# Another order of work for the graph phases, with written-out sequences for the first five and the last four turns

## The chip, the cores and the metric

The kernel runs on one core of a Trainium2 chip. A core has five engines that run side by side, each through its own list of instructions in order: TensorE (PE, with its weight loads as PEld), VectorE (DVE), ScalarE (ACT), GpSimd (POOL) and SyncE (SP, which here only issues transfers). They meet at semaphores. Nothing is reordered on an engine: an instruction that waits holds up all that stands behind it. The metric is the device time of one execution in microseconds (us); lower is better.

## The reference, cut to what matters

Thirty-two graphs of 256 nodes with 128 features go through four residual layers:

```python
x = x + gnn(layernorm(x), adj)          # messages over adj, divided by the degree, relu
x = x + ffn(layernorm(x))               # soft slices, a two-way state-space scan over the 64 slices, and back
x = x + attention(layernorm(x), adj)    # leaky logits, masked by adj, softmax over nodes, elu
x = x + recurrence(layernorm(x))        # gates i, g, o; 256 steps, one after the other
```

The second layer forms logits of 8 heads x 64 slices per node, a softmax, the weighted mean of the nodes per slice ("states"), a projection of the states to z, x, B, C and dt, a short convolution, a scan forwards and backwards with decays `exp(dt * A)`, a gate, an RMS norm, an output projection, and the way back to the nodes with the same softmax weights. The first three layers work on each graph by itself. The recurrence runs along the nodes, for all graphs together, and so begins when the last graph is through.

## The kernel before, in words

`prepare` loads and folds the weights. `graphs` runs the first three layers on 16 pairs of graphs. `recurrence` runs the fourth. The change touches `graphs` alone, and of it only the order.

`graphs` is a software pipeline written by hand. The work on one pair is cut into phases: `gnn` (first layer), `slc` (slices: logits, softmax, pooled states, and the transposes of the softmax weights, "shares"), `hyd` with `dt` and `gate` (the state-space part), and `att` (third layer). In turn k the phases work on different pairs: `gnn` on pair k, `slc` on k-1, `hyd`, `dt` and `gate` on k-2, `att` on k-3 (`LAG`). A stage with a `+` in its name is done one turn later still. `ORDER` lists the stages of a turn for each engine. An engine goes through its list in each turn, and each stage waits for what it needs by semaphore. `run` does one turn; `turns` runs the first turns written out, the middle ones in a loop of the engine's own, and the last ones written out again. In the first and last turns the same list is gone through, and stages of pairs that don't exist are skipped.

Stages that the text below names, with their lines in this kernel:

- on PE: `slc.statesT` (L1271, from `states`), `hyd.project_bc` (L1358 and L1381, the projection to B, C and dt, the first work on a pair's states), `hyd.project_x0` to `x3` and `gate.project0` to `3` (L1358), `slc.logits` (L1320), `dt.turn` (L1388, a transpose of dt * A), `att.bilinear` (L1475), `att.values0` and `1` (L1483), `att.logits0` and `1` (L1494), `gnn.messages0` and `1` (L1303), `att.weights` (L1504), `hyd.y` (L1423), `att.out` (L1514), `hyd.out` (L1440), `hyd.squares` (L1431), `hyd.token_rows` (L1454), `hyd.add` (L1463).
- on DVE: the chain of small steps on dt that ends in `dt.sum` (L805) and `dt.a` (L810), `hyd.activate_bc` (L817, writes `bT` and `cT`), `hyd.scan_bw` and `hyd.scan_fw` (L842), `att.minus_max` (L920), `hyd.mix_fw` (L853), `hyd.mix` (L858), `hyd.gated` (L863).
- on POOL: `dt.starts_bw` and `dt.starts_fw` (L1212, write `seed`), the shares (L1191), `hyd.diag`, `hyd.mix_bw`, `hyd.mix_diag` (L1218, L1227, L1233).
- on SP: `dt.decay_out` (L560) stores the decays of a pair to HBM, `dt.decay_in` (L567) waits for that and reads them back broadcast to all partitions into `dec`; L542 and L547 load the adjacency for `gnn` and `att`, 512 KB each; L552 stores the result of a pair.

One chain crosses all engines once a turn: `project_bc` -> the dt chain on DVE -> `dt.turn` -> decays on ACT -> out to HBM and back -> the two scans -> `mix` -> `hyd.y` on PE -> `gated` on DVE -> `hyd.out` -> `token_rows` -> `hyd.add`, and behind it in PE's list the next pair's `statesT` and `project_bc`.

Of the kernel before, what the change touches and what calls it, by code (L numbers as in the profile page):

```python
# [85 lines left out]
def started(i):  # L86
# [67 lines left out]
        hyd.out+ hyd.squares+ slc.pooled1+ hyd.token_rows+ slc.states+ hyd.add+ slc.statesT+ slc.sharesT0+
        hyd.project_bc hyd.project_x0 slc.sharesT1+ hyd.project_x1 slc.sharesT2+ slc.sharesT3+ hyd.project_x2
        slc.norm att.norm hyd.project_x3 slc.logits0 att.bilinear dt.turn gnn.norm slc.logits1 att.values0
        att.values1 att.logits0 gate.project0 gnn.hidden0 slc.logits2 gnn.hidden1 hyd.cb att.logits1 slc.logits3
# [3 lines left out]
        hyd.transpose+ att.exp1+ att.weights0+ att.weights1+ slc.logits3+ hyd.gated+ hyd.out+ slc.pooled0+
        slc.pooled1+ att.elu+ hyd.spread0+ hyd.spread1+ slc.statesT+ hyd.conv_bc slc.sharesT0+ dt.exp
        slc.sharesT1+ slc.sharesT2+ slc.sharesT3+ slc.norm att.norm hyd.activate_bc gnn.adjacency hyd.conv_x
        dt.decay att.bilinear gnn.norm slc.logits0 att.values0 att.values1 hyd.activate_x att.logits0
        gnn.hidden0 slc.logits1 gnn.hidden1 hyd.cb att.exp0 att.logits1 slc.logits2 gate.z""",
    "vector": """
        att.negative+ slc.inverse3+ gnn.degree1+ gnn.inverse1+ gnn.scale1+ gnn.mixed1+ hyd.squares+ gnn.add+
        gnn.stats att.elu+ att.add+ slc.norms+ slc.inverse_norms+ slc.states+ slc.stats slc.moments slc.var
        gnn.moments gnn.var hyd.add+ slc.rows att.stats gnn.rows att.moments dt.raw att.var dt.neg hyd.tap_bc1
        dt.den dt.inv dt.s dt.s2 dt.series0 att.rows dt.series1 hyd.tap_bc0 dt.series2 dt.series3 att.mask  # L170
# [1682 lines left out]
```

How the kernel before makes its waits and increments, by code:

```python
            @block.sync  # L324
            def _(sp):
                for dst, src in loads[0::2]:
                    sp.dma_start(dst, src).then_inc(loaded, 16)
                sp.wait_ge(zeroed, 1)
                sp.dma_start(a_1[:, F - 1:F], t_in["a_1"]).then_inc(loaded, 16)
                sp.dma_start(X_tiles[:, 0:TP, :], x_rows[:, 0:TP, :]).then_inc(first_x_loaded, 16)
# [1 line left out]
            @block.gpsimd  # L332
            def _(pool):
                nc.gpsimd.memset(a_1[:], 0.0).then_inc(zeroed, 1)
                nc.gpsimd.memset(row_gnn[:, 0:F], 0.0)
                nc.gpsimd.memset(last_row[:, 0:F - 1], 0.0)
                nc.gpsimd.memset(last_row[:, F - 1:F], 1.0)
                nc.gpsimd.memset(w["ones"][:], 1.0)
                nc.gpsimd.memset(w["root"][:], -0.5).then_inc(zeroed, 1)
                pool.wait_ge(loaded, all_loaded)
                nc.gpsimd.tensor_scalar(w["v_near"][:], raw_v[:], F16_MAX, -F16_MAX, ALU.min, ALU.max).then_inc(split, 1)
                pool.wait_ge(split, 1)
                for part in range(3):
                    nc.gpsimd.tensor_copy(w["v"][:, part, :], raw_v[:]).then_inc(split, 1)
                    if part < 2:
                        pool.wait_ge(split, 2 * part + 2)
                        nc.gpsimd.tensor_tensor(raw_v[:], raw_v[:], w["v"][:, part, :], ALU.subtract).then_inc(split, 1)
                        pool.wait_ge(split, 2 * part + 3)
```

## Time and profile before

| | us |
|---|---|
| median of 3 runs (lowest, highest) | 1291.24 (1288.67, 1291.62) |
| the profiled execution's own time | 1290.61 |
| its span, first to last instruction | 1288.8 |
| `graphs`, from the first adjacency cast to the last add on DVE | 41.3 to 834.1 |
| recurrence | 834.1 to 1288.8 |

Busy over the whole span: PE 85%, DVE 73%, ACT 42%, POOL 26%. These are means over two very different parts. In `graphs`, from pair to pair, the same turn repeats every 45.8 us. In the recurrence a short chain over PE, ACT and DVE repeats 256 times. The profile is read here stage by stage: the windows give the busy time of each engine between two times, the timeline gives the rows of one turn, and a row that ends in square brackets tells how long its engine had been idle before it, and for whom.

### The profile page before, as it was taken

How to read it: one execution, taken by the hardware profiler on the slowest of the kernel's cores; microseconds unless marked ns; L12 is line 12 of the kernel's file. 1: busy time of each engine (PE TensorE's matmuls, PEld its weight loads, DVE VectorE, ACT ScalarE, POOL GpSimd, SP SyncE). 2: the span in 40 equal slices, each digit the busy share in tenths (PEclk: the TensorE clock that was granted, in tenths of full speed). 3: DMA queues.
4: the chain of work that ended last, by engine and by line, in shares of the span. 5: the costliest groups of instructions: out<-in, count | busy, mean ns of one | idle time of the engine just before them, and what ended most of it. 6: DMA issues, size and time to landing. Idle time of an engine off the chain costs nothing. (4 is left out here: it accounts for less than half of the span.)

```text
span 1288.8 us, 33809 instructions
## 1 busy us (share of the span) xinstructions
...
## 2 busy tenths in 40 slices
...
DMA packets 55878, 48.31 MB, mean 37 GB/s; under 512 B 6391, under 2 KB 50683, under 8 KB 55836
## 3 DMA queue, kind: packets, MB, share of 16 engines
q1 hardware_dynamic: 49940, 39.64, 10.7%
...
q14 instruction: 21, 0.17, 0.0%
...
## 5 line engine op out<-in xcount | busy, mean ns | idle before, releaser
L1786 PEld LDWEIGHTS bank<-h_parts,v_rec 128*128 128x128 bf16 x2304 | 75.1, 96 | 177.7 <-DVE h_parts L1661 177.6
L1786 PE MATMUL bank<-h_parts,v_rec 128*128 128x32 f16 x2304 | 100.1, 178 | 89.5 <-DVE h_parts L1661 89.3
L1770 PE MATMUL bank<-v_rec 128*128 128x384 bf16 x759 | 165.5, 327 | 0.0
L1358 PE MATMUL bank<-statesT,w_in 128*128 128x128 f32 x1152 | 153.2, 278 | 4.7 <-ACT statesT L988 4.7
L1358 PEld LDWEIGHTS bank<-statesT,w_in 128*128 128x128 f32 x1152 | 142.0, 193 | 16.9 <-issue 9.5
L1733 POOL TENSOR_TENSOR rstd<-var,root 128x1 f32<-128x1 f32 x64 | 34.6, 540 | 398.1 <-DVE var L1628 398.1
L1706 ACT ACTIVATE factor<-bank 128x32 f32<-128x32 f32 x256 | 51.1, 200 | 203.5 <-PE bank L1791 203.5
L1655 DVE TENSOR_TENSOR_SCAN cell<-factor,addend 128x64 f32<-128x64 f32 x256 | 74.8, 292 | 73.8 <-ACT addend L1708 61.2
L1191 POOL TENSOR_TENSOR shares<-expo,ssum 128x512 f32<-128x512 f32 x64 | 71.9, 1125 | 190.3 <-DVE ssum L704 190.3
L1661 DVE TENSOR_TENSOR h_parts<-o_gate,tanh_c 128x32 f16<-128x32 f32 x256 | 49.2, 192 | 76.1 <-ACT tanh_c L1712 76.1
L1762 PE MATMUL bank<-rowsT,u_rec 128*128 128x128 f32 x384 | 91.4, 322 | 0.4 <-ACT rowsT L1700 0.4
L1712 ACT ACTIVATE tanh_c<-cell 128x32 f32<-128x32 f32 x256 | 58.8, 230 | 69.2 <-DVE cell L1655 69.2
L1770 PEld LDWEIGHTS bank<-v_rec 128*128 128x128 bf16 x759 | 70.0, 98 | 19.0 <-issue 0.3
L1320 PE MATMUL bank<-w_logits,rowsT_slc 128*128 128x512 f32 x128 | 67.1, 606 | 0.8 <-ACT rowsT_slc L988 0.7
L1329 PE MATMUL bank<-shares,rows_slc 128*128 128x512 f32 x128 | 61.9, 606 | 4.8 <-POOL shares L1191 4.8
L1017 ACT ACTIVATE expo<-expo 128x512 f32<-128x512 f32 x64 | 40.4, 631 | 53.6 <-DVE expo L687 53.6
L1463 PE MATMUL bank<-spread,sharesT 128*128 128x128 f32 x512 | 60.7, 277 | 1.4 <-ACT spread L1107 1.4
L1791 PE MATMUL bank<-h_parts,v_near 128*128 128x32 f16 x768 | 61.6, 181 | 0.0
L1440 PE MATMUL bank<-gated,w_out 128*128 128x128 f32 x512 | 59.9, 275 | 1.0 <-DVE gated L863 1.0
L1762 PEld LDWEIGHTS bank<-rowsT,u_rec 128*128 128x128 f32 x384 | 58.1, 192 | 3.5 <-ACT rowsT L1700 0.7
L1463 PEld LDWEIGHTS bank<-spread,sharesT 128*128 128x128 f32 x512 | 58.5, 192 | 1.7 <-ACT spread L1107 1.7
L1440 PEld LDWEIGHTS bank<-gated,w_out 128*128 128x128 f32 x512 | 58.5, 192 | 1.1 <-issue 1.1
...
## 6 DMA issues: line engine op xcount, KB each, us to landing
...
adj_a<-in_adj SPq DMA_DIRECT2D x16, 512.0 KB, 3.7
adj_t<-in_adj SPq DMA_DIRECT2D x16, 512.0 KB, 4.4
...
```

What stands on the lines that cost most here:

```text
L1191: Q.tensor_tensor(heads(shares[:, n, :]), heads(expo[:, n % 2, :]), broadcast(ssum[:, 1, n, :], 2, G), ALU.mult).then_inc(*s["slc_pool"].g ...
L1320: T.matmul(bank[3 - n % 2][:, :], rowsT["slc"][:, n * 128:(n + 1) * 128], pairs[:, :, ::-1] if n // 2 else pairs, start=True, stop=True).t ...
L1329: last = T.matmul(bank[3 - b][:, :], rows["slc"][:, 2 * b + k, :], shares[:, 2 * b + k, :], start=(k == 0), stop=(k == 1))
L1358: last = T.matmul(psum[:, (j % KT) * 128:(j % KT + 1) * 128], w["in"][:, k, j * 128:(j + 1) * 128], statesT[:, k, :], start=(k == 0), stop ...
L1440: last = T.matmul(bank[4][:, m * 128:(m + 1) * 128], w["out"][:, k, m * 128:(m + 1) * 128], gated[:, k, :], start=(k == 0), stop=(k == KT ...
L1463: last = T.matmul(bank[4][:, n * 128:(n + 1) * 128], sharesT[:, m, n * 128:(n + 1) * 128], spread[:, n // 2, m, :], start=(m == 0), stop=( ...
L1655: V.tensor_tensor_scan(out=cell[:].rearrange("p b e -> p (b e)"), data0=factor[:].rearrange("p b e -> p (b e)"), data1=addend[:].rearrange ...
L1712: S.activation(tanh_c[:], cell[:, :, 1], ACT.Tanh).then_inc(*rec.give(f"tanh_c{k}"))
L1762: last = T.matmul(gates[q % 2][g][:, 0:C], w["u"][:, g * F:(g + 1) * F], rowsT[:, q % 2, :], start=True, stop=False, skip_group_check=True)
L1770: T.matmul(bank[6][:, C:4 * C], w["v"][:, 0, 0:F], w["v"][:, n, :], start=True, stop=True)
L1786: T.matmul(gates[q % 2][g][:, k * B:(k + 1) * B], w["v"][:, share, g * F:(g + 1) * F], h_parts[:, 0, :], start=False, stop=True, skip_grou ...
L1791: T.matmul(gates[q % 2][g][:, k * B:(k + 1) * B], w["v_near"][:, g * F:(g + 1) * F], h_parts[:, 1, :], start=False, stop=True, skip_group_ ...
```

## The change

`ORDER` is replaced: another order within the steady turn, with more stages marked `+`. The loop now begins at turn 5 and ends at turn 15 on every engine (`LAST` is the largest lag over all engines, 4). What comes ahead of the loop and behind it is no longer the same list with stages skipped: `FIRST_TURNS` and `LAST_TURNS` name for each engine a sequence of phases, and `turns` takes from each phase its next stage, in the phase's own order. So phases are merged freely, but no stage overtakes another of its own phase. No instruction is added to or taken from the work.

```diff
 ORDER = {engine: [...]
     "sync": """
-        gnn.stats att.stats dt.decay_out dt.decay_in att.add""",
+        dt.decay_out+ gnn.stats dt.decay_in+ att.add+ att.stats""",
...
+LAST = max(LAG[phase] + late for table in ORDER.values() for phase, _, late in table)
+FIRST_TURNS = {
...
+    "tensor": """
+        gnn*5 slc*3 gnn*2 slc gnn slc gnn slc gnn slc*4 hyd slc*2 hyd slc*2 hyd slc gnn slc hyd*2 slc gnn dt slc
...
+LAST_TURNS = {
...
+    "tensor": """
+        gnn gate*2 att gate*2 slc att gnn hyd att hyd slc hyd gnn hyd slc hyd slc*2 hyd slc*2 gate slc*2 hyd*2
...
 def turns(eng, engine, stages):
 
-    last = max(LAG[phase] + late for phase, _, late in ORDER[engine])
-    for k in range(last + 1):
-        run(engine, stages, k)
-    with eng.Fori(last + 1, NP) as k:
-        run(engine, stages, k)
-    for k in range(NP, NP + last):
-        run(engine, stages, k)
+    loop = LAST + 1
+    of_pair = {phase: [stage for late in (0, 1) for p, stage, l in ORDER[engine] if p == phase and l == late] for phase in LAG}
+    begun = dict.fromkeys(LAG, 0)
+
+    def advance(words):
+        for word in words.split():
+            phase, _, n = word.partition("*")
+            for _ in range(int(n or 1)):
+                i, k = divmod(begun[phase], len(of_pair[phase]))
+                stages[phase, of_pair[phase][k]](i)
+                begun[phase] += 1
+
+    advance(FIRST_TURNS[engine])
+    with eng.Fori(loop, NP) as k:
+        run(engine, stages, k)
+    for phase in LAG:
+        begun[phase] += (NP - loop) * len(of_pair[phase])
+    advance(LAST_TURNS[engine])
```

In the rows below, lines of the changed kernel are 59 higher than those of the same instruction before (58 in SP's loop of turns). Waits and counters between the instructions are left out.

Place 1, PE in the steady turn, from `att.bilinear` on. Before:

```order
L1475 MATMUL bank7<-rowsT_att,w_bilinear 128x512
L1388 MATMUL bank6<-consts,dtv 16x128
L1271 MATMUL bank0<-consts,rows_gnn 128x128 x4
L1320 MATMUL bank2<-w_logits,rowsT_slc 128x512
L1483 MATMUL bank1<-w_att,rowsT_att 128x256 x2
L1483 MATMUL bank7<-w_att,rowsT_att 128x256 x2
L1494 MATMUL bank1<-rowsT_att,bil 128x256 x2
L1358 MATMUL bank4<-statesT,w_in 128x128 x4
```

The same place in the changed kernel:

```order
L1534 MATMUL bank7<-rowsT_att,w_bilinear 128x512
L1542 MATMUL bank1<-w_att,rowsT_att 128x256 x2
L1330 MATMUL bank0<-consts,rows_gnn 128x128 x4
L1447 MATMUL bank6<-consts,dtv 16x128
L1379 MATMUL bank3<-w_logits,rowsT_slc 128x512
L1542 MATMUL bank7<-w_att,rowsT_att 128x256 x2
L1553 MATMUL bank1<-rowsT_att,bil 128x256 x2
```

`dt.turn` (from `dtv`) now stands behind a second logits matmul, `att.values0` (into bank1) and `gnn.norm`, and four other groups stand between `values0` and `att.logits0` (bank1 again), where before there was only `values1`.

Place 2, the decay chain. SP in the steady turn, before:

```order
L542 DMA adj_a<-in_adj 128x4x256
L547 DMA adj_t<-in_adj 128x4x256
L560 DMA decay_scratch<-decay_row 16x2x64
L567 DMA dec<-decay_scratch 64x1044
L552 DMA x_scratch<-X 128x2x128
```

SP in the changed kernel:

```order
L619 DMA decay_scratch<-decay_row 16x2x64
L601 DMA adj_a<-in_adj 128x4x256
L626 DMA dec<-decay_scratch 64x1044
L611 DMA x_scratch<-X 128x2x128
L606 DMA adj_t<-in_adj 128x4x256
```

An adjacency load of 512 KB now goes out between the store of the decays and their way back (two issues of `dec` and two of `x_scratch` in each). DVE in the same turn, around `dt.a`, before:

```order
L798 SCALAR_TENSOR_TENSOR dtv<-dtv 128x16
L805 SCALAR_TENSOR_TENSOR dtv<-dtv 128x16
L810 TENSOR_TENSOR dtv<-dtv,neg_A 128x16
L817 SCALAR_TENSOR_TENSOR bT<-th,cx 64x128
L817 SCALAR_TENSOR_TENSOR cT<-th,cx 64x128
L676 TENSOR_REDUCE smax<-bank3 128x8
```

DVE in the changed kernel:

```order
L876 SCALAR_TENSOR_TENSOR bT<-th,cx 64x128
L876 SCALAR_TENSOR_TENSOR cT<-th,cx 64x128
L851 SCALAR_TENSOR_TENSOR dtv<-dtv 128x16
L735 TENSOR_REDUCE smax<-bank3 128x8
L952 TENSOR_SCALAR mask<-adj_t 128x1024
L857 SCALAR_TENSOR_TENSOR dtv<-dtv 128x16
L746 TENSOR_TENSOR expo<-bank3,smax 128x512
L864 SCALAR_TENSOR_TENSOR dtv<-dtv 128x16
L735 TENSOR_REDUCE smax<-bank2 128x8
L869 TENSOR_TENSOR dtv<-dtv,neg_A 128x16
```

`dt.a` (the row with `neg_A`) is now behind `activate_bc`, two of the maxima of the logits and the subtraction of the first.

Place 3, PE behind the loop, the last pair's `hyd` part. Before (from `gate.project2` on):

```order
L1358 MATMUL bank<-statesT,w_in 128x128 x8
L1271 MATMUL bank<-consts,xs 128x128 x4
L1504 MATMUL bank<-consts,e_t 128x128 x4
L1423 MATMUL bank<-mix,xtok 64x64 x16
L1514 MATMUL bank<-vals,attT 128x128 x8
L1440 MATMUL bank<-gated,w_out 128x128 x16
L1431 MATMUL bank<-ones,sq_sum 128x1 x2
L1454 MATMUL bank<-w_fin,outT 64x128 x16
L1463 MATMUL bank<-spread,sharesT 128x128 x16
```

The changed kernel there:

```order
L1553 MATMUL bank<-rowsT_att,bil 128x256 x2
L1482 MATMUL bank<-mix,xtok 64x64 x16
L1563 MATMUL bank<-consts,e_t 128x128 x4
L1499 MATMUL bank<-gated,w_out 128x128 x16
L1563 MATMUL bank<-consts,e_t 128x128 x4
L1490 MATMUL bank<-ones,sq_sum 128x1 x2
L1513 MATMUL bank<-w_fin,outT 64x128 x16
L1573 MATMUL bank<-vals,attT 128x128 x8
L1522 MATMUL bank<-spread,sharesT 128x128 x16
```

`att.out` of the pair before (from `vals,attT`) no longer stands between `hyd.y` and `hyd.out`; it stands between `token_rows` and `hyd.add`.

## Rows read from the trace of the kernel before

**Rows 1.** Windows of `graphs` from one `project_bc` to another: length, busy (instructions), granted clock, DMA

```profile
core 0: us, PE busy (x) PEld busy (x) DVE busy (x) ACT busy (x) POOL busy (x), PEclk, DMA share, GB/s
41.34:83.96 42.62, 26.46 (x96) 17.20 (x97) 22.52 (x85) 10.22 (x16) 7.33 (x7) 0.99 0.08 25
83.96:171.34 87.38, 82.18 (x674) 68.60 (x673) 70.68 (x235) 41.97 (x85) 37.35 (x33) 0.99 0.13 37
171.34:674.78 503.44, 486.05 (x3949) 405.80 (x3949) 452.21 (x1442) 254.40 (x539) 203.69 (x177) 1.00 0.14 40
674.78:765.31 90.53, 84.39 (x690) 70.11 (x691) 74.60 (x222) 44.20 (x94) 33.76 (x30) 1.00 0.12 36
765.31:834.10 68.79, 46.53 (x333) 39.98 (x333) 33.33 (x106) 23.49 (x54) 11.56 (x10) 0.82 0.08 20
```

**Rows 2.** Timeline of PE in one steady turn: start, busy, what, idle before

```profile
455.09 0.27 PE L1388 MATMUL bank<-consts,dtv 128*16 128x128 f32 x1
459.56 1.13 PE L1494 MATMUL bank<-rowsT_att,bil 128*128 128x256 f32 x4 [1.17 <-ACT vals L988]
474.06 1.16 PE L1303 MATMUL bank<-hid,adj_f 128*128 128x129 f32 x8
475.35 0.69 PE L1423 MATMUL bank<-mix,xtok 64*64 64x64 f32 x32
490.19 0.60 PE L1271 MATMUL bank<-consts,states 128*128 128x128 f32 x4
```

**Rows 3.** Timeline of DVE in the same turn

```profile
453.70 0.17 DVE L810 TENSOR_TENSOR dtv<-dtv,neg_A 128x16 f32<-128x16 f32 x1
453.89 1.06 DVE L817 SCALAR_TENSOR_TENSOR bT<-th,cx 64x128 f32<-64x128 f32 x1
464.88 1.23 DVE L842 TENSOR_TENSOR_SCAN seed<-dec,seed 128x520 f32<-128x520 f32 x1
471.12 1.11 DVE L920 TENSOR_SCALAR amax<-amax 128x2 f32<-128x2 f32 x1
474.52 0.68 DVE L858 TENSOR_TENSOR mix<-mix 128x512 f32<-128x512 f32 x1
```

**Rows 4.** Timeline of POOL in the same turn, and DVE's bT in the last pair

```profile
453.75 2.12 POOL L1212 TENSOR_TENSOR seed<-consts,dtv 128x520 f32<-128x520 f32 x2 [3.79 <-DVE dtv L805]
470.75 1.45 POOL L1233 TENSOR_TENSOR mix<-mix,diag 128x512 f32<-128x512 f32 x1
772.90 0.28 DVE L817 SCALAR_TENSOR_TENSOR bT<-th,cx 64x128 f32<-64x128 f32 x1
```

**Rows 5.** DMA issues of a steady turn: count, KB each, us from issue to landing

```profile
adj_a<-in_adj SPq DMA_DIRECT2D x1, 512.0 KB, 3.7
adj_t<-in_adj SPq DMA_DIRECT2D x1, 512.0 KB, 4.6
```

**Rows 6.** Timeline of the last pair: PE, and two rows of DVE

```profile
765.31 1.13 PE L1358 MATMUL bank<-statesT,w_in 128*128 128x128 f32 x8 [0.33 <-ACT statesT L988]
773.40 0.27 PE L1388 MATMUL bank<-consts,dtv 128*16 128x128 f32 x1
780.81 1.24 DVE L842 TENSOR_TENSOR_SCAN seed<-dec,seed 128x520 f32<-128x520 f32 x1 [1.03 <-DMA dec<-decay_scratch]
789.10 1.13 PE L1423 MATMUL bank<-mix,xtok 64*64 64x64 f32 x32
790.30 0.76 DVE L863 TENSOR_TENSOR gated<-bank,zg 128x256 f32<-128x256 f32 x2 [1.64 <-PE bank L1423]
790.16 3.35 PE L1514 MATMUL bank<-vals,attT 128*128 128x128 f32 x16
793.35 3.74 PE L1440 MATMUL bank<-gated,w_out 128*128 128x128 f32 x32
800.40 3.84 PE L1463 MATMUL bank<-spread,sharesT 128*128 128x128 f32 x32 [1.44 <-ACT spread L1107]
```

**Rows 7.** Timeline of PE in the first turns, pair 0, and the second `project_bc`

```profile
110.37 0.69 PE L1423 MATMUL bank<-mix,xtok 64*64 64x64 f32 x32
125.98 1.13 PE L1358 MATMUL bank<-statesT,w_in 128*128 128x128 f32 x8 [0.33 <-ACT statesT L988]
```

More of the change, by code:

```diff
@@ L151 @@
     "sync": """
-        gnn.stats att.stats dt.decay_out dt.decay_in att.add""",
+        dt.decay_out+ gnn.stats dt.decay_in+ att.add+ att.stats""",
     "tensor": """
[L154 to L157, printed above, removed]
@@ L158 @@
-        gate.project1 gnn.messages0 att.weights0 gate.project2 gate.project3 hyd.transpose slc.pooled0
-        att.weights1 gnn.messages1 hyd.y att.out""",
-    "scalar": """
[L161 to L165, printed above, removed]
@@ L166 @@
-    "vector": """
[L167 to L170, printed above, removed]
-        dt.series4 dt.series5 dt.series6 dt.log dt.sum dt.a hyd.activate_bc slc.max0 hyd.tap_x1 slc.minus_max0
-        slc.max1 hyd.tap_x0 slc.minus_max1 slc.sum0 hyd.activate_x att.leaky0 slc.inverse0 att.masked0
-        att.minus_max0 slc.max2 hyd.scan_bw hyd.skip hyd.scan_fw slc.minus_max2 slc.sum1 att.leaky1 gnn.degree0
-        slc.inverse1 att.masked1 gnn.inverse0 att.minus_max1 hyd.mix_fw gnn.scale0 slc.max3 gnn.mixed0 gate.z
-        hyd.mix slc.minus_max3 slc.sum2 hyd.gated slc.inverse2 att.inverse slc.sum3 att.out""",
+        gate.project0+ gate.project1+ gnn.hidden1+ gate.project2+ gate.project3+ slc.pooled0+ att.weights0+
@@ new lines @@
+        att.weights1+ gnn.messages0+ hyd.y+ att.out+ hyd.out+ slc.pooled1+ hyd.squares+ gnn.messages1+
+        hyd.token_rows+ slc.states+ hyd.add+ slc.statesT+ slc.sharesT0+ hyd.project_bc slc.sharesT1+
+        hyd.project_x0 slc.sharesT2+ slc.sharesT3+ hyd.project_x1 slc.norm hyd.project_x2 att.norm slc.logits0
+        hyd.project_x3 slc.logits1 att.bilinear att.values0 gnn.norm dt.turn slc.logits2 att.values1 att.logits0
+        gnn.hidden0 att.logits1 slc.logits3 hyd.cb hyd.transpose""",
```

61 lines of the change are left out of this document (58 added, 3 removed).

## The prediction

> **What bounds the kernel now.** I read the windows first, with `graphs` cut at five starts of `project_bc`. In each row set PE's busy time beside the length [rows 1]. From 171.34 to 674.78 there are eleven turns: 503.44 / 11 = 45.77 us each, PE busy 486.05 / 11 = 44.19, DVE 41.11, ACT and POOL about half. So PE sets the steady turn and has 1.58 us idle in each. DVE is close behind. The two ends are looser: idle PE is 5.2 us in the second row, 6.1 in the fourth, 22.3 in the fifth, where the granted clock is also 0.82. The recurrence (454.7 us, the span less 834.1) isn't touched. All that an order can win lies in idle PE: at most 11 x 1.58 = 17.4 in the steady turns, and some part of 33.6 at the ends.
>
> Second, one steady turn row by row. I count from the start of `statesT`, 490.19 and, one turn of 45.81 earlier, 444.38 [rows 2]. `dt.turn` is at +10.7, `hyd.y` at +31.0, the next `statesT` at +45.8. The largest wait of PE is 1.17 us before `att.logits0`, for ACT to empty the bank that `values0` has filled. On DVE [rows 3] `dt.a` ends at +9.5, `scan_bw` starts at +20.5, `mix` ends at +30.8, just ahead of `hyd.y`. So the decay chain is nearly as long as PE's list. The last pair shows the chain bare: from `dt.turn` at 773.40 to `scan_bw` at 780.81, which waited for the decays' transfer, 7.4 us [rows 6].
>
> **The steady turn, on PE alone.** The new list has between `statesT` and `hyd.y` the same stages as before, but for `messages1`, which goes behind `squares`. Its pitch is 475.35 - 474.06 = 1.29, its busy time 1.16 [rows 2]. Four groups now cover the emptying of `values0`, so the wait of 1.17 goes. PE could reach `y` at 31.0 - 1.3 - 1.2 = 28.5. From `y` to the next `statesT` it took 490.19 - 475.35 = 14.8; with `messages1` 15.9 (I take 1.1). PE's own turn: 44.4. What is late next?
>
> **The steady turn, the decay chain.** `dt.turn` moves behind three groups. Before, from its start to the wait (459.56 - 1.17 = 458.4) PE did `gnn.norm`, one logits matmul and two values in 3.3 us; the new list has all but one value ahead, about 2.3. So PE comes to it at +13.0. I add 0.3, since `att.rows` on DVE now has 0.8 us of small steps ahead of it and `att.norm` on PE had little slack: +13.3. On DVE, `dt.a` gets ahead of it two short passes (`activate_bc`, 0.28 each alone [rows 4]), three passes over 128x512 (0.68 each, as `mix` [rows 3]) and `gnn.var`, 0.2: 9.5 + 0.6 + 2.0 + 0.2 = 12.3, and I give 0.5 for waits on the logits: 12.8. That is ahead of PE, so the wait it could cost is hidden by 0.5 us.
>
> It may be more, for POOL. `bT` took 1.06 us while POOL ran the starts, 0.28 where POOL was idle; `minus_max` on two columns took 1.11 and ended as POOL's `mix_diag` ended (471.12 + 1.11 = 472.2, 470.75 + 1.45 = 472.2) [rows 3, 4]. So some DVE instructions stand still while POOL runs. In the new order `activate_bc` is ahead of `dt.sum`, which releases the starts: 2 x 0.78 = 1.6 us less on DVE. But `dt.a` now comes one pass behind `dt.sum`, in the middle of the starts: it can cost up to half of POOL's 2.12, 1.06 us, `dt.turn` then at +13.9. The Trainium skill (GPSIMD Engine Reference, Key points) says that GpSimd shares its SBUF interfaces with VectorE and contends with instructions that have two SBUF inputs; `dt.a` has two. By that rule the turn would be 0.6 longer than by the row of `dt.a` alone, where the starts had not begun.
>
> Decays ready: 13.3 + 7.4 = 20.7. DVE gets to `scan_bw` at 20.5 - 1.6 + 0.2 = 19.1 and waits 1.6; nothing is lost by that unless the rest is late. From `scan_bw` to the end of `mix` DVE took 475.20 - 464.88 = 10.3. Five steps leave this stretch: one maximum (0.68), the two halves of `mixed0` (about 0.6) and three tiny ones, 1.4 in all; 8.9 stay. If `minus_max` isn't held by POOL, 8.0. `mix` ends at 28.7 to 29.6; I take 29.0, and `y` starts at 29.1. The turn is then 29.1 + 15.9 = 45.0, a gain of 0.8; over eleven turns **8.8**. The bounds: 44.4 (PE's own), 11 x 1.4 = 15.1 gained. Above: 29.7 + 0.6 (`dt.a` held) + 0.9 for the transfer (next) = 31.2, turn 47.1, 11 x 1.3 = 14.6 lost.
>
> The transfer: on SP an adjacency load now goes out between the decays' store and their return. The second of two such loads, issued right behind the first, lands 0.9 us later after its issue than the first (4.6 against 3.7) [rows 5]. I take that as what a transfer behind 512 KB can lose, and 0.1 as likely, since the return is issued only when the store has landed and most of the load is through.
>
> **The last turns.** Fourth row of [rows 1]: 90.53 us with 6.1 idle, of which 2 x 1.2 are the same wait before `att.logits0`. I take 3.0 gained, bounds 0 and 6. Fifth row, from `project_bc` of the last pair [rows 6]: `turn` at +8.1, `y` at +23.8, `hyd.out` at +28.0. In the new lists `dt.a` no longer has `att.rows` and the mask ahead, so `turn` comes when PE gets there: +7.0, a gain of 1.1. `hyd.out` had to wait for `att.out` of the pair before (3.35 us, at the low clock); now only a group of four transposes stands between, and `gated` ends at 790.30 + 0.76 = 791.1, 2.2 ahead of 793.35. Two passes of `att` behind `scan_fw` leave the stretch to `mix`, 0.6 more. Together 3.9. What is moved behind costs: four transposes (0.4), and `att.out`, 1.9 at full clock, where PE had waited 1.44 for `spread`: 0.5, and 1.9 if the clock is still low. I take 1.0. Net 2.9, bounds 1 and 4. Sum **5.9**.
>
> **The first turns.** Nothing changes before 83.96. Then 87.38 with 5.2 idle. The way from `y` of pair 0 to the next `project_bc` took 125.98 - 110.37 = 15.6 [rows 7]; the new list has `pooled1` and `states` ahead of `y`, 3.7 less behind it, but `y` itself is bound by the decay chain and comes some 1 later. I take **2.5** gained, bounds -1 and 5.
>
> **The sum** goes by the profiled execution: 1290.6 - 8.8 - 5.9 - 2.5 = 1273.4. Its own time is 0.6 under the median of the runs shown, so I predict 1274.
>
> **The rivals.**
> *The wait only moves.* The turn stays at 45.8, because `y` waits for `mix` as long as PE waited for the values: it needs `mix` at +29.8, only 0.8 over my value. For it: DVE's 41.1 of 45.8 and the collisions with POOL. Against: DVE sheds 1.6 us. The ends gain all the same: 1290.6 - 8.4 = 1282.
> *The decays come late and the kernel gets slower.* One mechanism: the return of the decays lands behind the adjacency load. From a delay that puts the turn 8.4 / 11 = 0.8 above 45.8, thus `mix` at +30.6, the gains at the ends are used up. With the transfer 0.9 late, `dt.a` held 0.6 and all of DVE's collisions kept, the turn is 47.1: 1290.6 + 14.6 - 8.4 = 1297. The Trainium skill (DMA: Bandwidth & Descriptors, Queues, rings and completion order) states that each DMA engine takes a ring's descriptors in order, which speaks for it; that adj_t landed 0.9 later behind adj_a agrees. Against: in time the store needs to land, most of the load is under way.
> *PE alone sets the turn.* 44.4 and the better ends (6 + 3 + 4): 1290.6 - 15.1 - 13 = 1262.
> *Ends and turn cancel.* A turn of 46.3 with 6 gained at the ends: no difference.
>
> **How the numbers follow.** My forecast, a turn of 44.7 to 45.4, has 0.50 (1266 to 1280); PE alone 0.12; the wait that only moves 0.16; cancel 0.12; slower 0.10. A measurement of this kernel can tell about 0.3%, 3.9 us, from no change: faster 0.78, same 0.12, slower 0.10. The range takes in PE alone and most of the cancelling case: 1262 to 1292.
>
> **What would show each step.** In the profile after: the windows from one `project_bc` to the next should be 45.0; the wait of `att.logits0` for the values gone; a wait of PE at `hyd.y` for `mix`, 0.5 us or so, in its place; DVE idle 1 to 2 us before `scan_bw`, for the decays' transfer; `bT` at 0.28 and `dt.a` above 0.17. The last `project_bc` to the last add: 66 instead of 68.8. If DVE's idle time before `scan_bw` is over 3 us, the transfer is late and the turn is at 46 or above. If PE's idle in the steady turn is below 0.5 us, I have put the decay chain too long. If the recurrence differs by over 1 us, something moved that I don't see.

## The result, and the profile after

The changed kernel is slower: 1306.45 us median of 4 runs (1304.56 to 1307.73) against 1291.43 of the kernel before in the same sitting (4 runs, 1288.67 to 1293.33); ratio 1.0117, 95% interval 1.0094 to 1.0140. Ratios here and below are of fast runs alone, which leaves out one run of 5596 us among the twelve of e9. I had forecast 1274. Its profiled execution took 1307.73 us with a span of 1306.0, 17.2 more than the span of before.

Windows from one `project_bc` to another as in [rows 1], without the first row; the fourth ends with the last add on DVE and the fifth is the recurrence. Line numbers of the new kernel are 59 higher:

```profile
core 0: us, PE busy (x) PEld busy (x) DVE busy (x) ACT busy (x) POOL busy (x), PEclk, DMA share, GB/s
83.14:172.73 89.59, 83.56 (x673) 70.75 (x674) 73.65 (x234) 42.92 (x86) 38.16 (x32) 0.97 0.09 25
172.73:690.57 517.84, 485.75 (x3952) 410.82 (x3950) 447.96 (x1436) 255.87 (x539) 201.01 (x176) 1.00 0.14 41
690.57:781.05 90.48, 85.82 (x686) 72.98 (x687) 71.87 (x219) 44.03 (x94) 34.53 (x30) 0.96 0.08 22
781.05:851.22 70.17, 47.92 (x339) 40.74 (x337) 37.10 (x109) 23.57 (x54) 12.45 (x11) 0.82 0.11 31
851.22:1306.00 454.78, 353.30 (x4343) 227.65 (x4343) 284.07 (x1601) 170.16 (x1089) 35.07 (x69) 0.98 0.07 19
```

The loss is in the second row: eleven turns of 517.84 / 11 = 47.08 us instead of 45.77, 14.4 in all, with PE's busy time unchanged (485.75, before 486.05). PE does the same work and waits more. The first turns (first row) take 2.2 more and the last pair (fourth row) 1.4; the two turns of the third row and the recurrence are as before, and `graphs` starts 0.8 earlier. That adds up to the 17.2. The granted clock is also to be read: 0.97 in the first row and 0.96 in the third, where the kernel before had 0.99 and 1.00.

What PE and DVE wait for in the steady turns (engine, line, waited for what; us in total, times, longest):

```profile
DVE seed L901 <- DMA dec<-decay_scratch: 23.0, 11, 2.7
PE bank L1482 <- DVE mix L917: 15.0, 11, 1.4
PE bank L1388 <- POOL shares L1250: 11.5, 11, 1.5
PE bank L1417 <- ACT statesT L1047: 3.4, 11, 0.3
```

The wait of `att.logits0` for the values [rows 2] is gone, as meant. The loss is in two other waits: PE waits 1.4 us a turn before `hyd.y` for `mix`, and 1.0 before `pooled0` for POOL's shares; both stand behind DVE's `scan_bw`, which waits 2.1 a turn for the decays.

One steady turn, which answers to [rows 2 to 4]. Its `statesT` starts at 454.27, the count below is from there. PE, then DVE, POOL and SP (start, busy, what, idle before):

```profile
467.27 0.27 PE L1447 MATMUL bank<-consts,dtv 128*16 128x128 f32 x1
480.42 1.98 PE L1388 MATMUL bank<-shares,rows_slc 128*128 128x512 f32 x4 [1.53 <-POOL shares L1250]
485.74 0.69 PE L1482 MATMUL bank<-mix,xtok 64*64 64x64 f32 x32 [1.37 <-DVE mix L917]
466.22 0.65 DVE L869 TENSOR_TENSOR dtv<-dtv,neg_A 128x16 f32<-128x16 f32 x1
475.73 1.24 DVE L901 TENSOR_TENSOR_SCAN seed<-dec,seed 128x520 f32<-128x520 f32 x1 [2.67 <-DMA dec<-decay_scratch]
480.61 1.03 DVE L979 TENSOR_SCALAR amax<-amax 128x2 f32<-128x2 f32 x1
481.55 1.23 DVE L901 TENSOR_TENSOR_SCAN seed<-dec,seed 128x520 f32<-128x520 f32 x1
482.81 1.58 DVE L912 TENSOR_TENSOR mix<-seed,cb 128x512 f32<-128x512 f32 x1
479.09 1.19 POOL L1250 TENSOR_TENSOR shares<-expo,ssum 128x512 f32<-128x512 f32 x1 [0.94 <-DVE ssum L763]
480.25 1.36 POOL L1286 TENSOR_TENSOR mix<-seed,cb 128x512 f32<-128x512 f32 x1
481.69 2.15 POOL L1292 TENSOR_TENSOR mix<-mix,diag 128x512 f32<-128x512 f32 x1
468.02 0.34 SPq L619 DMA_DIRECT2D decay_scratch<-decay_row  x1
468.66 0.39 SPq L601 DMA_DIRECT2D adj_a<-in_adj  x1
469.64 1.18 SPq L626 DMA_DIRECT2D dec<-decay_scratch  x2
```

`dt.turn` is at +13.0, `scan_bw` at +21.5, `y` at +31.5, and from `y` to the next `statesT` it takes 16.05. Two things are to be seen. The decays come late: from `dt.turn` to `scan_bw` 8.5 us, and over the eleven turns their return takes 4.1 / 4.6 / 5.4 us (least, median, most) from issue to landing, before 3.5 / 3.8 / 4.3. And between `scan_bw` and `mix` the passes of DVE and POOL stretch one another: `mix_fw` (L912) 1.58 beside `mix_diag` (L1292), which took 2.15 beside `scan_fw`.

### The profile page after: what moved, and what is told of

Read it like the earlier page. It is cut to its first block and busy times, and to the rows that moved or that the text cites. A ratio compares the mean times of both kernels' runs of the same rounds, so it can differ in the third digit from the quotient of the medians.

```text
span 1306.0 us, 33715 instructions
## 1 busy us (share of the span) xinstructions
PE 1103.8 (85%) x10145; PEld 849.5 (65%) x10145; DVE 946.8 (72%) x3723; ACT 549.4 (42%) x1883; POOL 335.2 (26%) x348
## 5 line engine op out<-in xcount | busy, mean ns | idle before, releaser
L1417 PE MATMUL bank<-statesT,w_in 128*128 128x128 f32 x1152 | 149.3, 278 | 3.8 <-ACT statesT L1047 3.8
L1388 PE MATMUL bank<-shares,rows_slc 128*128 128x512 f32 x128 | 61.8, 605 | 12.8 <-POOL shares L1250 12.8
L1499 PE MATMUL bank<-gated,w_out 128*128 128x128 f32 x512 | 63.9, 286 | 0.0
L1499 PEld LDWEIGHTS bank<-gated,w_out 128*128 128x128 f32 x512 | 62.3, 202 | 0.5 <-DVE gated L922 0.5
L901 DVE TENSOR_TENSOR_SCAN seed<-dec,seed 128x520 f32<-128x520 f32 x32 | 41.4, 1295 | 24.3 <-DMA dec<-decay_scratch 24.2
## 6 DMA issues: line engine op xcount, KB each, us to landing
w_out<-in_hy_out_wT ACTq DMA_DIRECT2D x1, 1024.0 KB, 12.2
```

The lines of the kernel that those rows point to most:

```text
L1417: last = T.matmul(psum[:, (j % KT) * 128:(j % KT + 1) * 128], w["in"][:, k, j * 128:(j + 1) * 128], statesT[:, k, :], start=(k == 0), stop ...
L1499: last = T.matmul(bank[4][:, m * 128:(m + 1) * 128], w["out"][:, k, m * 128:(m + 1) * 128], gated[:, k, :], start=(k == 0), stop=(k == KT ...
```

## The experiments

Two theories for the steady turn. **A**: the decays are late, because `dt.turn` was moved back and because their return travels behind the adjacency load. **B**: POOL's new order (`shares1` ahead of `mix_bw`) puts its passes beside DVE's last ones ahead of `mix`. A turn below is always the mean of the eleven steady ones in the profile, taken between starts of the dt part of `project_bc` (its 16 columns, 1.0 behind the start of `project_bc`); + counts there are from that part. Ratios are to the kernel before.

**e1, the adjacency load behind the return** (SP):

```diff
-dt.decay_out+ gnn.stats dt.decay_in+ att.add+ att.stats
+dt.decay_out+ dt.decay_in+ gnn.stats att.add+ att.stats
```

> The changed kernel with one thing moved: in the loop SP issues the decays' return right behind their store and the adjacency load behind both. Theory A (the return is late because it travels behind 512 KB): the two dec transfers land 3.8 us after their issue instead of 4.6, DVE's wait before scan_bw falls from 2.7 to about 1.8, y comes 0.9 earlier, the turn is 46.2 instead of 47.1 and the kernel 11 x 0.9 = 10 us faster than the changed one: 1296. Theory B (what holds y is the stretch scan_bw to mix, where DVE and POOL stretch each other): the landing changes but the turn stays at 47.0, 1306.

Measured: 1303.32 us, ratio 1.0093 (1.0074 to 1.0113). The return lands in 3.9 (4.6), and DVE's wait falls to the first row here (sum over the steady turns):

```profile
DVE seed L901 <- DMA dec<-decay_scratch: 17.6, 11, 2.2
PE bank L1482 <- DVE mix L917: 15.0, 11, 1.4
```

The turn is 46.59, 0.5 less, not the 0.9 I had expected. The load is a part of the cause, and the smaller one: the experiments below give the place of the chain 1.2 us.

**e2, no return at all** (dec keeps its zeros; nothing waits for it).

> The changed kernel without the return of the decays: dec keeps its zeros, scan_bw waits for no transfer, all other work stays. This leaves out the two dec transfers of each pair. It shows what the whole decay chain costs in the steady turn. Theory A (the chain turn, decays, scan_bw sets y): DVE reaches scan_bw at +18.8 and starts there, 2.7 earlier, so y would come at +28.8 and the turn falls to 44.7 to 45.0: 1306 - 11 x 2.2 - 3 at the ends = about 1279. Theory B (the collisions set y): the gain is under 1 us a turn, 1297 or more.

Measured: 1285.94, ratio 0.9956 (0.9938 to 0.9975), turn 45.22. The lateness of the decays costs 47.09 - 45.22 = 1.87 us a turn, 20.6 in all: more than the whole loss. Yet PE still waits for `mix` in each turn, and the turn isn't at PE's own 44.4:

```profile
472.35 0.69 PE L1476 MATMUL bank<-mix,xtok 64*64 64x64 f32 x32 [0.96 <-DVE mix L911]
```

**e4, the chain early, first attempt.** PE `att.bilinear dt.turn att.values0 gnn.norm`; DVE `series4 series5 series6 log sum a` without a break, then `activate_bc max0 mask minus_max0 max1`; ACT:

```diff
-slc.logits0 att.bilinear att.values0 dt.decay gnn.norm
+slc.logits0 att.bilinear dt.decay att.values0 gnn.norm
```

> The changed kernel with the decays' chain put early again in the loop: dt.turn right behind att.bilinear on PE, dt.decay right behind att.bilinear on ACT, and on DVE series4 to dt.a ahead of activate_bc, max0, mask, minus_max0 and max1. Theory A (the decays are the last to come): dt.turn at +10.7 instead of +13.0, decays ready at +19.2, scan_bw at +19.2, y 2 us earlier, turn about 45.2, 1306 - 11 x 1.9 = 1285. Rival (the maxima that are now later on DVE hold the logits' banks, so PE waits before logits2 and DVE comes to scan_bw no earlier): turn 46.5 or more, 1300 or above.

Measured: 1322.79, ratio 1.0238 (1.0211 to 1.0264), turn 48.22. A miss by my own edit, and a useful one. ACT in that kernel:

```profile
478.81 0.63 ACT L1075 ACTIVATE expo<-expo 128x512 f32<-128x512 f32 x1 [1.81 <-DVE expo L745]
479.34 0.57 ACT L1046 COPY bil<-bank 128x512 f32<-128x512 f32 x1
479.81 0.26 ACT L1138 ACTIVATE decay_row<-bank 16x128 f32<-16x128 f32 x1
```

`dt.turn` was ready at 477.01 + 0.27, but the decay stood behind an exponential that waited for DVE, and ran at 479.81: counted from the dt part of `project_bc` +12.2, where the changed kernel has it at +11.0. The decays 1.2 later, the turn 1.13 longer: a delay of the decays went into the turn almost in full.

**e5, the chain early, ACT too; e1's SP list.** ACT `hyd.conv_x dt.decay slc.logits0`; PE as e4; DVE:

```diff
-dt.series6 att.mask dt.log slc.minus_max0 dt.sum slc.max1 dt.a slc.minus_max1 slc.sum0 hyd.tap_x1
+dt.series6 dt.log slc.minus_max0 dt.sum dt.a slc.max1 slc.minus_max1 slc.sum0 att.mask hyd.tap_x1
```

> The early decay chain again, with the ACT list mended (in the last attempt dt.decay stood behind the exponential of the first logits, which waits for DVE) and SP issuing the adjacency load behind the return: PE dt.turn right behind att.bilinear, ACT dt.decay ahead of slc.logits0, DVE max1 and the mask behind dt.a, SP decay_out, decay_in, then the adjacency load. Theory (the decays are the last to come, 1.4 us from turn and decay, 0.5 from the load): turn at +9.4 after project_bc's dt part instead of +10.7, no wait of DVE before scan_bw, turn of the loop 45.2, which is what the kernel without the return has; 1286 to 1289. Rival (max1 held back costs the logits' bank and PE waits before logits2): turn 46.2 or more, 1298 or above.

Measured: 1298.86, ratio 1.0040 (1.0026 to 1.0053), turn 45.98. DVE no longer waits for the decays, but arrives 1.1 later than in e2 itself. The mask, with what POOL did beside it:

```profile
466.67 1.56 DVE L951 TENSOR_SCALAR mask<-adj_t 128x1024 f32<-128x1024 int32 x1
466.41 1.27 POOL L1260 TENSOR_TENSOR X<-X,out_b 128x512 f32 x1
```

**e9, the same with the mask in its old place**, ahead of `dt.log`:

> The kernel with the early chain, and the mask back in its place ahead of dt.log: beside POOL's bias pass it took 1.56 us instead of 0.69, and scan_bw came 1.1 later than in the kernel without the return. So against the changed kernel only these move: PE dt.turn behind att.bilinear, ACT dt.decay ahead of slc.logits0, DVE max1 behind dt.a, SP the adjacency load behind the return. Theory A: turn of the loop 45.2 to 45.4, kernel 1288 to 1291. Rival (the decays come 0.5 late after all, since dt.a waits for the mask): 45.8, 1296.

Measured: 1291.14, ratio 0.9992 (0.9981 to 1.0004), turn 45.41. The mask takes 0.69 there, and the turn is within 0.2 of the kernel without a return. Theory A is shown: moving the chain forward (on PE, ACT and DVE) and the load back wins 1.7 us a turn, 0.5 of it by the load (e1) and 1.2 by the chain, and makes the changed kernel as fast as the one before.

**e7, e6, e10: POOL's order**, in the changed kernel (e7), on e5 (e6) and on e9 (e10). POOL's stage `slc.logits2` is `shares1`:

```diff
-hyd.diag+ slc.logits2+ hyd.mix_bw+ hyd.mix_diag+
+hyd.diag+ hyd.mix_bw+ slc.logits2+ hyd.mix_diag+
```

> The changed kernel with nothing but POOL's mix_bw ahead of shares1. Theory A (decays late, nothing else): the turn stays at 47.0, 1306. Theory B (collisions cost on top of it): 0.5 to 1 us less a turn, 46.2, 1296 to 1301. Rival: shares1 comes 0.4 later and pooled0 with it, which PE covers, since it waits 1.4 for mix anyway.

> The kernel with the early chain, and on POOL mix_bw ahead of shares1 (diag, mix_bw, shares1, mix_diag). Without the wait for the decays y hangs on DVE from scan_bw to mix, 10.2 us of which about 2.6 are passes stretched while POOL runs. Theory B (collisions): POOL is done 1 us earlier, masked1, minus_max1 and mix_fw meet it less, mix comes 0.5 to 1 earlier, turn 44.4 to 44.8, 1277 to 1282. Rival (DVE meets POOL as often, at other passes): turn 45.2 as the kernel with the early chain alone, 1287.

> The last kernel with POOL's mix_bw ahead of shares1 as well: both causes taken away, otherwise the order of the change. Theory A and B together: y at +26.0 instead of +29.1, held by PE and DVE alike, turn 44.4 to 44.7, kernel 1279 to 1284, faster than both. Rival (PE then waits for shares1 or for xs, which the early chain delays): 45.2, 1289.

Measured: e7 1305.68, ratio 1.0095 (1.0080 to 1.0110), turn 46.50; e6 1290.52, 0.9984 (0.9971 to 0.9997), turn 45.35; e10 **1282.19, 0.9938 (0.9921 to 0.9955)**, turn 44.71. So POOL's order is worth 0.6 to 0.7 us a turn with or without the early chain. (In e7 the steady turns are 6.4 us shorter in the profile and the runs barely show it: its first two turns took 5.0 longer, at a granted clock of 0.94.) The passes in e6, DVE and POOL:

```profile
468.50 1.23 DVE L899 TENSOR_TENSOR_SCAN seed<-dec,seed 128x520 f32<-128x520 f32 x1
469.76 0.69 DVE L910 TENSOR_TENSOR mix<-seed,cb 128x512 f32<-128x512 f32 x1
467.11 1.44 POOL L1290 TENSOR_TENSOR mix<-mix,diag 128x512 f32<-128x512 f32 x1
```

`mix_diag` is done as `scan_fw` begins: 1.44 instead of 2.15, and `mix_fw` 0.69 instead of 1.58. The eleven turns of e10 as one window (columns as above), and its `hyd.y`, at +26.0 after the dt part, where PE hardly waits any more:

```profile
174.97:666.82 491.85, 481.37 (x3952) 408.74 (x3951) 438.71 (x1440) 255.50 (x540) 191.65 (x176) 1.00 0.16 43
```
```profile
470.50 0.69 PE L1480 MATMUL bank<-mix,xtok 64*64 64x64 f32 x32 [0.21 <-DVE mix L915]
```

**e8, e6 with `scan_fw` right behind `skip`** (DVE), as the kernel before has it:

> The kernel with the early chain and POOL's mix_bw first, and on DVE scan_fw right behind skip as the kernel before had it, so that mix_fw hangs on nothing late. DVE's sum of work up to mix is the same; shares1 comes 1.2 later. Theory B (what counts is which passes lie beside POOL's): mix moves by up to 0.8 either way, turn 44.5 to 45.5. Rival (pooled0 gets late by shares1 and holds y): turn 45.8 or more, 1292.

Measured: 1290.53, ratio 0.9988 (0.9975 to 1.0001), turn 45.39: no difference from e6.

**e11 and e12: one part of the change put into the kernel before.** e11 gets SP's new list, e12 POOL's (`shares1` ahead of `mix_bw`):

```diff
-gnn.stats att.stats dt.decay_out dt.decay_in att.add
+dt.decay_out+ gnn.stats dt.decay_in+ att.add+ att.stats
```
```diff
-slc.logits1+ hyd.diag+ hyd.mix_bw+ slc.logits2+ hyd.mix_diag+
+slc.logits1+ hyd.diag+ slc.logits2+ hyd.mix_bw+ hyd.mix_diag+
```

> The kernel before with nothing but SP's list of the change: store of the decays, adjacency load, return of the decays, store of x, second load. Theory A (the late return only costs because the chain has no slack in the new order): the return lands 0.7 later, 4.6 instead of 3.8, and since DVE reaches scan_bw some 3 us behind it the turn stays at 45.77, the kernel at 1291 to 1293. Rival (SP's order costs by itself): 46.3 or more, 1297.

> The kernel before with nothing but POOL's order of the change: shares1 ahead of mix_bw. Theory B (this order brings mix_bw and mix_diag beside DVE's last passes ahead of mix, and mix_fw and mix_diag are stretched by 0.9 and 0.7): mix 0.5 to 1 us later, and it was just in time, so the turn is 46.2 to 46.7 and the kernel 1296 to 1302. Rival (PE's own slack in that place covers it, or shares1 earlier wins it back): 45.8, 1292.

e11: 1294.54, ratio 1.0027 (1.0012 to 1.0041). The return lands in 4.7 and the steady turn is 45.77, as expected. The 3 us are lost elsewhere. In the first turn nothing covers the transfer. `scan_bw` of pair 0 there and its SP rows, then `scan_bw` of the kernel before:

```profile
103.11 1.24 DVE L842 TENSOR_TENSOR_SCAN seed<-dec,seed 128x520 f32<-128x520 f32 x1 [3.16 <-DMA dec<-decay_scratch]
94.74 0.42 SPq L542 DMA_DIRECT2D adj_a<-in_adj  x1
95.74 1.13 SPq L567 DMA_DIRECT2D dec<-decay_scratch  x2
```
```profile
101.64 1.24 DVE L842 TENSOR_TENSOR_SCAN seed<-dec,seed 128x520 f32<-128x520 f32 x1 [1.08 <-DMA dec<-decay_scratch]
```

From the issue of the return to the scan: 103.11 - 95.74 = 7.4, before 101.64 - 96.34 = 5.3. The same 512 KB ahead of it cost 0.8 in the steady turn and 2.1 here. The whole first turn is 3.8 longer in this profile, with 3.4 us of it at half clock, but e12, whose SP list is the old one, has 3.4 more too, so that the profile gives the load no more than the 2.1, and whether these make the 3 us of the runs isn't shown.

e12: 1291.25, ratio 0.9998 (0.9986 to 1.0010), turn 45.68. Theory B by itself had said 1296 to 1302, and that fell. The rows, DVE and POOL:

```profile
475.37 0.68 DVE L852 TENSOR_TENSOR mix<-seed,cb 128x512 f32<-128x512 f32 x1
475.51 1.67 POOL L1232 TENSOR_TENSOR mix<-mix,diag 128x512 f32<-128x512 f32 x1
```

Here `mix_fw` started 0.14 ahead of `mix_diag` and kept its 0.68; `mix_diag` was the one to wait (1.67; in the last pair, where it is all but done when `mix_fw` starts, 1.32). What POOL's order costs hangs on which of the two is first: in e12 it is DVE, in the changed kernel POOL, by 1.1 us.

**e3, the new lists with `turns` of before** (stages of absent pairs skipped, no merged sequences):

> The changed kernel with the five new lists but with turns of before: the first four and the last turns are the same lists with the stages of absent pairs skipped, no merged sequences. Theory (the merged sequences gain nothing, they lost 2.2 us in the first turns and 1 in the last): within 3 us of the changed kernel, 1304 to 1309. Rival (the sequences gain what they were expected to, some 8 us, and the new order loses it at the ends first): 1313 or more, with the stretch from the last project_bc to the last add above 73 instead of 69.8.

Measured: 1313.13, ratio 1.0170 (1.0151 to 1.0190), turn 47.11. The rival is right: against skipping the merged sequences gain 6.7 us. In the profile, counted from the dt part, the first turns take 91.4 without them (88.6 with), the next to last 91.9 (90.4), the last pair 70.3 (69.3); `mix` and `y` hang on the same late chain there.

**The ends: e14 and e13, e15, e16, e17 and e18.** The last pair of the changed kernel, DVE, POOL and PE:

```profile
787.34 3.65 DVE L668 TENSOR_SCALAR rows_att<-X,moments_att,rstd_att 128x127 f32<-128x127 f32 x4
797.34 0.69 DVE L884 SCALAR_TENSOR_TENSOR xs<-th,cx 128x512 f32<-128x512 f32 x1 [2.96 <-ACT th L1133]
787.36 1.06 POOL L1271 TENSOR_TENSOR seed<-consts,dtv 128x520 f32<-128x520 f32 x1 [1.70 <-DVE dtv L864]
791.04 0.66 PE L1330 MATMUL bank<-consts,rows_att 128*128 128x128 f32 x4 [2.13 <-DVE rows_att L668]
807.15 1.13 PE L1482 MATMUL bank<-mix,xtok 64*64 64x64 f32 x32 [3.63 <-DVE mix L917]
```

And the window behind that wait (columns as above):

```profile
807.20:809.20 2.00, 2.00 (x37) 1.66 (x37) 1.15 (x4) 0.07 (x1) 0.00 (x0) 0.50 0.00 0
```

`rows_att`, four steps that take 1.1 elsewhere, lasts as long as POOL's three passes. PE waits 2.1 for it, `xs` waits behind the tanh, `y` comes at +26.1 after `project_bc` and PE, idle for 3.6 us, is then granted 0.50, the 1.2 GHz of its two levels: `hyd.out` takes 5.6 us where it took 3.7.

PE was at half clock once before, for 3.4 us behind its wait for `rows_att`, and it is this that holds `xs` longer. e15 (below) has the same last sequences and the same `rows_att` of 3.65, but its clock stays up. First the changed kernel, then e15, the same place in each, and e15's `xs`:

```profile
792.40:795.70 3.30, 3.30 (x6) 2.00 (x7) 1.95 (x6) 0.59 (x1) 0.00 (x0) 0.50 0.74 199
```
```profile
763.85:767.15 3.30, 3.30 (x15) 2.40 (x16) 1.96 (x6) 1.81 (x4) 0.00 (x0) 1.00 0.61 162
767.15 0.69 DVE L882 SCALAR_TENSOR_TENSOR xs<-th,cx 128x512 f32<-128x512 f32 x1 [1.30 <-ACT th L1131]
```

In e15 and e6 `xs` waits 1.3 instead of 3.0, and `scan_bw` is at +14.4 instead of +16.0, with nothing moved in the last sequences. Why the clock falls there in some kernels and not in others, after the same wait of 2.1, is open.

e14 (in the changed kernel) and e13 (in e10) put `att.rows` ahead of `dt.sum` on DVE and `hyd.activate_x` ahead of `att.values0` on ACT. The words of the sequences are written out here as stages:

```diff
-dt.series5(15) dt.series6(15) dt.log(15) dt.sum(15) dt.a(15) att.rows(14)
+att.rows(14) dt.series5(15) dt.series6(15) dt.log(15) dt.sum(15) dt.a(15)
```

> The changed kernel with two moves in its last sequences only: DVE's rows_att of pair 14 goes ahead of dt.sum of pair 15, which lets POOL's starts run, and ACT's tanh of x ahead of the copy of the values. Theory (rows_att stretched by POOL and the tanh behind it made the last y late, and the clock fell while PE waited): rows_att 1.1 instead of 3.4 us, scan_bw at +13.6 instead of +16.0 after the dt part of the last project_bc, y at +22.8 instead of +25.2, last project_bc to last add 66 instead of 68.6; 1303.5 instead of 1306.4. Rival (the decays' transfer holds scan_bw, as in the kernel before): scan_bw at +15, gain under 1 us.

> The best kernel so far (early chain, POOL's mix_bw first) with the same two moves in the last sequences. Theory: the stretch from the last project_bc to the last add shrinks by 2 to 3 us, 1279.5 instead of 1282.2. Rival: under 1 us, 1282.

Measured: e14 1306.86, ratio 1.0110 (1.0095 to 1.0124); e13 1280.28, 0.9918 (0.9895 to 0.9941). `rows_att` takes 1.11 and `y` comes 1.7 earlier after the dt part, but the last pair shrinks by only 1.1 in the profile (69.3 to 68.2), and the runs don't tell either from the kernel it was made of. With `rows_att` ahead of the chain `dt.turn` comes 0.9 later (+6.7 instead of +5.8), and `scan_bw` now waits for the decays, at +15.0 instead of +16.0. So what the moves gain is that PE's stretch at half clock is gone; where it didn't come in the first place (e15), `scan_bw` is earlier still, at +14.4. e14's `scan_bw`:

```profile
800.20 1.24 DVE L901 TENSOR_TENSOR_SCAN seed<-dec,seed 128x520 f32<-128x520 f32 x1 [1.90 <-DMA dec<-decay_scratch]
```

e15 moves the chain of pair 1 in e10's first sequences (DVE `series5` to `a` straight behind `series4`; PE `dt.turn(1)` from behind `bilinear(0)` to behind `gate.project1(1)`; ACT `decay(1)` ahead of `hidden0(3)`); e16 has e13's and e15's moves:

> The best kernel so far with the decays of pair 1 early in the first sequences: DVE series5 to dt.a straight behind series4, ahead of sum0 and the mask; PE dt.turn ahead of the third logits and the bilinear; ACT the decay ahead of hidden0. Theory (the decays are what makes the second turn 46.6 instead of 45.4): dt.turn of pair 1 at +11 instead of +14.3, PE's wait of 1.4 for it gone, the turn 45.2 to 45.6, 1281. Rival (y of that turn hangs on DVE, which has maxima, sums and taps to do in any order): the turn stays at 46.6, 1282.

> The best kernel so far with the moves of the last two kernels together. Theory: their gains add, 1278.5. Rival: no more than one of them, 1280 or above.

Measured: e15 1279.40, ratio 0.9909 (0.9895 to 0.9923); e16 **1277.29, 0.9879 (0.9866 to 0.9893)**. `dt.turn` of pair 1 comes at +11.5 instead of +14.3 and that turn takes 45.3 instead of 46.6: the chain bound the first turns as well. (In seven of the thirteen profiles with pair 1's chain late, the changed kernel not among them, that turn has 3.4 us at half clock besides and takes 49.1 to 49.7; in the three with it early, e15 to e17, it doesn't happen.) e16 is the fastest kernel of the study, 1.2% faster than the kernel before and 2.3% than the changed one.

e17 (from e16) and e18 (from e14) send the second adjacency load ahead of the last decays' store instead of between store and return:

```diff
-dt.decay_out(15) att.stats(14) dt.decay_in(15)
+att.stats(14) dt.decay_out(15) dt.decay_in(15)
```

> The kernel with both ends mended, and in SP's last sequence the second adjacency load of pair 14 ahead of the decays' store of pair 15 instead of between store and return. Theory (the load delays store and return): out to return 1.6 us instead of 3.0, scan_bw at +13 instead of +15.0 after the dt part of the last project_bc, y at +21.5, last project_bc to last add 65.5 instead of 67.0, kernel 1275.8. Rival (scan_bw is then held by xs or the mask, the clock takes the rest): 1277.

> The changed kernel with the three moves of its last sequences (rows_att, tanh, load ahead of the store). Theory: scan_bw at +13, the stretch from the last project_bc to the last add 66 instead of 68.6, 2.5 us gained, 1304. Rival: under 1 us.

Measured: e17 1277.68, ratio 0.9899 (0.9881 to 0.9917); e18 1306.48, 1.0118 (1.0099 to 1.0137). The theory that the load holds the return falls. SP and DVE of e17:

```profile
752.33 0.49 SPq L604 DMA_DIRECT2D adj_t<-in_adj  x1
759.08 0.34 SPq L617 DMA_DIRECT2D decay_scratch<-decay_row  x1
761.94 1.11 SPq L624 DMA_DIRECT2D dec<-decay_scratch  x2
766.79 1.24 DVE L899 TENSOR_TENSOR_SCAN seed<-dec,seed 128x520 f32<-128x520 f32 x1 [2.60 <-DMA dec<-decay_scratch]
```

The load is out 6.7 us ahead of the store, and still the return can be issued only 2.9 after the store (1.6 in the steady turn) and `scan_bw` stays at +15.0. (The last pair is still 1.4 and 1.8 us shorter in these two profiles, with `hyd.out` less at half clock; the runs don't show it.) Why the store takes longer there is open, and it isn't the place alone: in the last pair of e1, e5, e6, e7 and e9, with the load between store and return as in the changed kernel, the return went out 1.4 to 1.6 behind the store, there 2.7.

## Why the prediction was wrong, step by step

**PE alone.** Right. e10, with both causes taken away, has steady turns of 44.4 to 44.6 from the third on, which is PE's own 44.4 by the working. From `y` to the next `statesT` 15.9 was said, 16.05 came.

**The decay chain, first part.** Right to 0.3: `dt.a` ends at +12.6 (12.8 said), `dt.turn` starts at +13.0 (13.3). `bT` takes 0.28, `dt.a` 0.65 instead of 0.17 beside the starts, hidden as said.

**The decay chain, the transfer.** This term was mis-sized. `dt.turn` to `scan_bw` took 8.5, not 7.4. I had the 0.9 for a transfer behind 512 KB in hand from [rows 5] and took 0.1, reasoning that the load would mostly be through. The return was issued 0.98 after the load: it was just under way. Its landing went from 3.8 to 4.6, and e1 gets 0.7 of that back. The other 0.3 I can't put on one row; like the rest it lies behind the issue of the return, from which `scan_bw` took 475.73 - 469.64 = 6.1, in the last pair before 5.0.

**From `scan_bw` to `mix`.** This is the step that failed most: 9.9 instead of 8.3 (29.0 - 20.7). I counted five steps out of the stretch and POOL's hold on `minus_max` away, and didn't ask where POOL's own passes would fall. They fell on `masked1` (1.25), `minus_max` (1.03 [rows 3: 1.11]) and, new, `mix_fw` (1.58). The first two were held before as well and are in the 8.9 of the working; 8.9 and 0.9 for `mix_fw` are 9.8 of the 9.9. So the bet on a free `minus_max` lost 0.6, and a term of 0.9 was missing. With DVE late by the transfer, `shares1` on POOL is late too, since it needs `inverse1` from behind `scan_bw`, and pushes `mix_bw` and `mix_diag` on to the end of the stretch. e6 shows the size: 0.9 on `mix_fw`, 0.7 on `mix_diag`, 0.6 on the turn.

Together: -0.3 + 1.1 + 1.6 + 0.1 = 2.4 us, the difference between `y` at +31.5 and the +29.1 forecast, in a turn of 47.5; in the mean of the eleven it is 47.08 - 45.0 = 2.1, 23 of the 32 us between 1274 and 1306. In the profiled executions, 1307.73 against the sum of 1273.4, the ends are the rest: 8.4 forecast as gained and 3.6 lost, less the 0.8 at the start of `graphs`.

**Which passes stretch.** This I should have worked out, and the rows say it. Held beside POOL's large passes are `bT`, `dt.a`, `mask`, `rows_att`, `minus_max`, `masked1`, `xs`, `mix_fw` and the scan on DVE; the sums, the maxima, `leaky` and `gate.z`, which read PSUM or one operand, keep their 0.68 beside any POOL pass. The Trainium skill (SBUF — State Buffer, Who interferes with whom) says that only the port pair shared by VectorE and GpSimd contends, that it is an exclusive lock for the whole instruction, and that the one that issues first blocks the other; two SBUF inputs or a two-port mode of the DVE instruction are the condition. This case's trace agrees in both directions: `mix_fw` 1.58 where `mix_diag` was first (changed kernel), `mix_diag` 1.67 and `mix_fw` 0.68 where `mix_fw` was (e12). It doesn't agree for POOL's `rstd` passes: they work on 4 columns and last 1.0 us in the profile, yet the `dt` steps beside them, 128x16 with both operands in SBUF as `dt.a`, keep their 0.17. The prediction drew on the short form of this in the Trainium skill (GPSIMD Engine Reference, Key points) for `dt.a` alone, and didn't put the rule to `mix_fw`.

**The ends.** Forecast +2.5 and +5.9 gained, measured 2.2 lost in the first turns, none gained in the next to last, 1.4 lost in the last pair. Two steps failed: I took what the sequences clear out of PE's way as gained, with the chain as it stood before, and I didn't ask what PE's clock would be behind a new wait. In the last pair `turn` did come at +6.7 (+7.0 said), but `scan_bw` not before +16.9, for `rows_att` and the half clock that followed it, so that `y` was at +26.1 instead of about 22; and `hyd.out`, started no later than before, ran at half clock. In the first turns 1.2 of the 2.2 us lie in the turn of pair 1 (46.6, before 45.4), and e15 gets 1.3 back there by the chain; the other 0.9 lie in the very first turn and are within its scatter. Where both ran at full clock but for 0.3 us (e6, e13) the sequences took 86.8 us, the kernel before 86.5, so they gain nothing there by themselves.

In the turn ahead of the last pair the order did gain what was forecast, and the clock took it back. The kernel before takes 44.7 us there. With the new last sequences PE waits 1.8 for `mix` in it (0.8 before), and about the end of that wait its clock falls to half: for 6.8 us in the changed kernel and in e10 (both 44.5), for 3.4 in thirteen others (42.9 to 43.6), not at all in e16 (41.9). So at full clock it is 2.8 shorter; 3.0 was forecast. The window of the changed kernel, with its `hyd.out`, and e16's `hyd.out`:

```profile
765.05:771.85 6.80, 6.45 (x57) 6.14 (x58) 3.30 (x15) 2.59 (x6) 1.99 (x2) 0.50 0.00 0
767.40 5.96 PE L1499 MATMUL bank<-gated,w_out 128*128 128x128 f32 x32
```
```profile
740.88 3.84 PE L1497 MATMUL bank<-gated,w_out 128*128 128x128 f32 x32 [0.28 <-DVE gated L920]
```

That the sequences are worth 6.7 against skipping (e3) I hadn't worked out, since I compared with the old order's ends.

**The rivals.** "The decays come late and the kernel gets slower" had its turn of 47.1 to the digit, and most of its mechanism: the transfer late and DVE's collisions kept. The digit is in part luck, for `dt.a` was held but cost the chain nothing (`dt.turn` at +13.0, not +13.9), and `mix_fw`, with its 0.9, isn't in it. It had a chance of 0.10 because I held each of its parts unlikely by itself; they aren't independent, since a late `scan_bw` is what keeps POOL's passes on DVE's last ones. Its 1297 was too low, since it counted the 8.4 of the ends as gained.

What stays open: 0.3 of the 1.1 us between `dt.turn` and `scan_bw`; the slow store; why PE falls to half clock behind one wait and not behind the same wait in another kernel; and the first turn, whose length varies from 40.0 to 44.9 us over the profiles of either order, mostly with the granted clock (1.00 down to 0.90), so that less than 3 us at that place can't be read from one profile.
